# Edge loop of a graph network: four ring places for gathered rows, an earlier arrival signal, and ScalarE's rel moved directly behind the relu

### What does this kernel compute?

```python
src, dst = (edge_index[0], edge_index[1])
msg_in = jnp.concatenate([x[src], x[dst], edge_attr], axis=-1)
h = jax.nn.relu(msg_in @ W_msg1 + b_msg1)
messages = h @ W_msg2 + b_msg2
aggregated = jax.ops.segment_sum(messages, dst, num_segments=x.shape[0])
...
```

### What does the change do?

The ring of gathered rows gets a fourth place. GpSimd signals the arrival of chunk c-1 after the second gather of chunk c instead of after the fourth. On ScalarE `lay_out` is split in two: `lay_rel`, with the register load of the chunk number ahead of it, comes directly behind the relu, and `lay_attr` stays behind the sums.

```diff
-RING = 3
+RING = 4
...
                 for q in range(ET):
                     nc.gpsimd.indirect_dma_start(...).then_inc(landed[c % 2], 16)
-                if c:
-                    pool.wait_ge(landed[(c - 1) % 2], 16 * ET * ((c - 1) // 2 + 1))
-                    pool.sem_inc(p_ready, 1)
+                    if c and q == 1:
+                        pool.wait_ge(landed[(c - 1) % 2], 16 * ET * ((c - 1) // 2 + 1))
+                        pool.sem_inc(p_ready, 1)
...
-            def lay_out(k, u, i):
-                b, f, j = u % 2, u % V, u // V
+            def lay_rel(k, u):
+                b, c = u % 2, chunks[u]
+                nc.scalar.activation(rel[b][:], keep["ab"][:, bass.ds(c, 1), :].squeeze(1), ACT.Identity, bias=keep["far"][:, bass.ds(k, 1)]).then_inc(rel_ready, 1)
+
+            def lay_attr(k, u, i):
+                f, j = u % V, u // V
                 c = chunks[u]
-                nc.scalar.activation(rel[b][:], keep["ab"][:, bass.ds(c, 1), :].squeeze(1), ACT.Identity, bias=keep["far"][:, bass.ds(k, 1)]).then_inc(rel_ready, 1)
...
                 nc.scalar.activation(msg[f][:, :, 17:MW], msg[f][:, :, 17:MW], ACT.Relu).then_inc(relu_done, 1)
+                more = not (isinstance(k, int) and k + 2 >= STEPS)
+                last, first = chunks.get(u - 1), chunks.get((u - 1) // V * V)
+                if more:
+                    ahead_u = (u + 2) % U
+                    to = chunks[ahead_u] = chunk(act, k + 2)
+                    if ahead_u % V == 0:
+                        firsts[ahead_u // V] = to
+                    lay_rel(k + 2, ahead_u)
                 if u:
-                    take_sums(k - 1, u - 1, i, chunks[u - 1], chunks[(u - 1) // V * V])
+                    take_sums(k - 1, u - 1, i, last, first)
                 elif not (isinstance(k, int) and k == 0):
                     take_sums(k - 1, U - 1, i - 1, chunk(act, k - 1), chunk(act, k - V))
-                if not (isinstance(k, int) and k + 2 >= STEPS):
-                    ahead_u = (u + 2) % U
-                    to = chunk(act, k + 2)
...
-                        lay_out(k + 2, ahead_u, i)
...
-                        lay_out(k + 2, ahead_u, i + 1)
+                if more:
+                    lay_attr(k + 2, ahead_u, i if ahead_u >= 2 else i + 1)
```

More of the change, by code:

```diff
@@ L617, in body @@
                 nc.scalar.activation(msg[f][:, :, 17:MW], msg[f][:, :, 17:MW], ACT.Relu).then_inc(relu_done, 1)
+                more = not (isinstance(k, int) and k + 2 >= STEPS)
[6 more added lines that the diff above has]
+                    lay_rel(k + 2, ahead_u)
                 if u:
-                    take_sums(k - 1, u - 1, i, chunks[u - 1], chunks[(u - 1) // V * V])
+                    take_sums(k - 1, u - 1, i, last, first)
                 elif not (isinstance(k, int) and k == 0):
                     take_sums(k - 1, U - 1, i - 1, chunk(act, k - 1), chunk(act, k - V))
-                if not (isinstance(k, int) and k + 2 >= STEPS):
-                    ahead_u = (u + 2) % U
-                    to = chunk(act, k + 2)
[L625 to L628, removed]
-                        lay_out(k + 2, ahead_u, i)
-                    else:
-                        chunks[ahead_u] = to
-                        lay_out(k + 2, ahead_u, i + 1)
+                if more:
+                    lay_attr(k + 2, ahead_u, i if ahead_u >= 2 else i + 1)
                 for s in range(2):
@@ L638, in _ @@
             chunks[0] = firsts[0] = chunk(act, 0)
-            lay_out(0, 0, 0)
+            lay_rel(0, 0)
+            lay_attr(0, 0, 0)
             chunks[1] = chunk(act, 1)
-            lay_out(1, 1, 0)
+            lay_rel(1, 1)
+            lay_attr(1, 1, 0)
             steps(act, body)
```

### Where does the old version spend its time?

The page is one execution under the profiler, slowest core; times in us unless marked ns, Lnnn a source line. Parts: engine busy times, 40 slices in busy tenths (PEclk is TensorE's granted clock), DMA queues, the critical chain, the costliest instruction groups (busy, mean ns, idle before and its releaser), DMA issues. The chain is left out here.

```text
span 3930.9 us, 63875 instructions
## 1 busy us (share of the span) xinstructions
PE 2680.2 (68%) x16020; PEld 1852.6 (47%) x16021; DVE 2759.2 (70%) x5541; ACT 1869.3 (48%) x4426; POOL 1736.9 (44%) x1741
## 2 busy tenths in 40 slices
PE   2699999999999768999997792486134444443441
PEld 2455555555555436777765682475022222221221
DVE  4677777777777542222259897997898888988886
ACT  4455555555555552111111462265956666665331
POOL 0666667666666620000000004400067777777776
PEclk6899999999999878999999896798566676666665
DMA  5333333333333410000000000011011111111111
GB/s 141 94 85 88 85 90 85 85 89 85 89 84 84 93 39 8 1 1 1 1 13 19 24 14 19 20 30 34 18 11 16 33 17 17 33 16 17 15 16 15
DMA packets 213909, 169.36 MB, mean 43 GB/s; under 512 B 110645, under 2 KB 191430, under 8 KB 213244
## 3 DMA queue, kind: packets, MB, share of 16 engines
q1 hardware_dynamic: 147238, 89.87, 9.0%
q0 software_dynamic: 50688, 65.00, 8.8%
q10 hardware_dynamic: 15830, 12.65, 1.2%
HBM read 143.30 MB, written 24.08 MB: 43 GB/s over the span
## 5 line engine op out<-in xcount | busy, mean ns | idle before, releaser
L513 POOL DMA_INDIRECT B_pg<-P_rows,src x784 | 837.4, 1068 | 495.8 <-issue 251.8
L1806 POOL DMA_INDIRECT F_got<-head_rows,F_index x800 | 765.6, 957 | 653.7 <-DVE F_index L1950 373.1
L1823 PE MATMUL F_psK<-counts_T,ident 125*125 125x447 f16 (+1 forms) x700 | 347.7, 497 | 701.9 <-ACT F_key L1849 532.4
L550 DVE TENSOR_SCALAR B_hot_m<-iota_key,B_rel 128x626 f16<-128x626 f16 x1280 | 418.1, 389 | 310.9 <-ACT B_rel L590 310.0
L1823 PEld LDWEIGHTS F_psK<-counts_T,ident 125*125 125x125 f16 x700 | 129.9, 186 | 842.5 <-ACT F_key L1849 459.4
L675 PE MATMUL B_psC<-B_hot_m,B_hot_lo 128*128 128x325 f16 (+1 forms) x2560 | 418.8, 308 | 41.8 <-DVE B_hot_d L552 33.2
L1407 POOL PARTITION_ALL_REDUCE E_one<-E_one x1 | 0.4, 377 | 966.0 <-issue 966.0
L690 PE MATMUL B_psG<-B_msg,B_hot_d 128*25 128x145 f32 x2560 | 401.9, 302 | 0.4 <-ACT B_place L601 0.4
L1678 PE MATMUL E_psO<-ha,spare 125*125 125x129 f32 x2500 | 342.5, 286 | 52.4 <-DVE spare L1522 39.8
L1849 ACT COPY F_key<-F_psK 125x447 f32<-125x447 f32 (+1 forms) x700 | 313.9, 553 | 121.6 <-DVE F_found L1948 77.6
L1947 DVE MAX8 F_top<-F_key 125x8 f32<-125x3125 f32 x100 | 340.9, 3409 | 24.3 <-ACT F_key L1849 24.1
(11 more groups left out here) (330 smaller groups left out, 4550.9 us busy)
## 6 DMA issues: line engine op xcount, KB each, us to landing
B_place<-edge_targets SPq DMA_DIRECT2D x80, 300.0 KB
F_got<-head_rows,F_index POOLq DMA_INDIRECT x800
B_pg<-P_rows,src POOLq DMA_INDIRECT x784
B_attr<-in_edge_attr SPq DMA_DIRECT2D x80, 128.0 KB
B_hT<-feature_parts SPq DMA_DIRECT2D x320, 27.0 KB
F_row<-a_j SPq DMA_DIRECT2D x4, 1562.5 KB
B_qw<-Q_parts SPq DMA_DIRECT2D x240, 25.0 KB
E_row<-target_bounds SPq DMA_DIRECT2D x10, 546.9 KB
```

Of the source, the lines that this page charges most:

```text
L513: nc.gpsimd.indirect_dma_start(out=pg[:, c % RING, q, :], out_offset=None, in_=t["P"], in_offset=bass.IndirectOffsetOnAxis(ap=keep["src"][ ...
L550: last = v.tensor_scalar(hot_m[b][:, q, :], keep["iota_key"][:], rel[b][:, q:q + 1], None, ALU.is_equal)
L1806: nc.gpsimd.indirect_dma_start(out=got[G % 2][:, (T % GT) * TOP + i, :], out_offset=None, in_=t["tab"], in_offset=bass.IndirectOffsetOnAxi ...
L1823: nc.tensor.matmul(psK[:, q, 0:w], keep["ident16"], CT[:, u * N + c:u * N + c + w], start=True, stop=False)
```

### What were the times without the change?

| what | value |
|---|---|
| time, median of 3 | 3927.25 us (3914.49 to 3927.87) |
| the profiled execution's own time | 3932.73 us |
| its span | 3930.9 us |
| granted TensorE clock, mean over the span | 0.830 |
| the edge loop: first to last `add` (L560) | 130.6 to 1348.7 us, 320 of them |
| VectorE's wait for `rel` ahead of L550, all of the loop | 310.0 us, 196 times |
| TensorE's wait for the counts' copy ahead of L683 | 57.7 us, 78 times |
| GpSimd's wait for `add` (a free place) ahead of L513 | 125.3 us, 90 times |
| VectorE's wait for GpSimd's arrival signal ahead of L560 | 6.0 us, 6 times |

### What did the forecast say?

The prediction took GpSimd to limit the edge loop, at about 1,100 us. It expected 1.25 us off each of 80 fourth steps, 100 us at most, less a quarter: 75 us, giving 3,852 us, range 3,818 to 3,902.

### Did it help?

The edit saved 1.7% of the run time.

| what | before | after |
|---|---|---|
| time, median of 4 runs each | 3926.57 us (3914.49 to 3927.87) | 3857.76 us (3844.45 to 3871.26) |
| the profiled execution's span | 3930.9 us | 3869.4 us |
| edge loop, first to last `add` (L560) | 1,218.1 us | 1,155.4 us |
| granted TensorE clock from 430 to 1030 us | 0.95 | 0.97 |

The ratio is 0.9829, 95% interval 0.9812 to 0.9846: 1.7% or 69 us faster. In the profiled executions the loop is 62.7 us shorter and the rest of the kernel differs by 1.2 us, so all of the gain is in the loop.

What follows compares the result with a forecast made beforehand.

Steps and rivals of the forecast that it cites:

- In the fourth steps: Edge loop, every fourth step: with rel directly behind the relu, 1.25 us go in each of 80, 100 us at most.
- 0.6 of each 1.04: Fourth steps: of TensorE's 1.04 us wait for the counts' copy about 0.6 go, as the store still stands ahead.
- GpSimd needs 1,089 us whatever the ring does: Edge loop: GpSimd's 837.4 us busy plus 251.8 us issue limit the gain; the loop can't get below about 1,100 us.
- The fourth place and the earlier signal take little by themselves: Edge loop's gathers: TensorE hardly waits for them, so both take little alone but absorb uneven chunks near GpSimd's floor.
- A quarter off for collisions with GpSimd and the clock: Edge loop's gain, 100 us at most: a quarter is taken off for these two, leaving 75 us.
- A fuller TensorE might be slowed by its clock: Edge loop: at a granted clock of 0.80 a 3.16 us step would take 3.95 us, the kernel ending near 3,970 us.

### Why was the prediction right in its time and wrong in a part of its reasons?

The time, 3857.76 us, lies 6 us from the forecast 3,852. **The main cause of the outcome is ScalarE's order**: with `rel` directly behind the relu and nothing else changed the kernel took 3813.14 us, 112 us less than before, and VectorE's wait for `rel` fell from 310.0 to 46.6 us. With GpSimd's changes alone it took 3931.31 us, against 3926.57 before. GpSimd's wait for a chunk's landing and its arrival signal, both moved from behind the fourth gather of the next chunk to behind the second, then give back about half of what was there to be had: with `rel` moved, four places and both left late the kernel took 3785.35 us (called the late variant below), and as changed 3857.76.

- *In the fourth steps, those with the store of the sums, ScalarE held up rel, VectorE and TensorE, and about 1.25 us of each would go, 100 us at most.* The mechanism was right, and in the late variant the 80 fourth steps are 100 us shorter in sum, counts to counts, 1.25 us each. The terms behind it were off both ways: all but 2.9 us of TensorE's 57.7 us of waits for the counts' copy went in the kernel after, not 0.6 of each 1.04 (ScalarE's idle stretch around the store fell from 2.13 to 0.90 us once rel and its register load came ahead of the store), and that wait was 0.72 us in the mean, not 1.04. That the sum of the fourth steps still came out is luck. What the sum left out is the step right behind a fourth one. In the kernel before 35 of these 80 steps took 4.78 us (median) at a mean granted clock of 0.64, the other 45 took 3.40 us at 1.00. In the late variant 4 of them took over 4 us, and that is another 50 us of the loop's 151.8 (1,218.1 to 1,066.3). The other half of the steps gained 1 us together.
- *GpSimd needs 1,089 us whatever the ring does, and the loop can't get below about 1,100.* This step failed. It took GpSimd's busy and issue time of the kernel before as fixed. GpSimd's gathers with all their gaps, start-up left out, filled 1,069 us in the late variant, whose loop took 1,066, and 1,162 us in the kernel after (899.0 + 373.5 - 110.1), whose loop took 1,155. What was taken for a floor moved with the moment of a wait and a signal.
- *The fourth place and the earlier signal take little by themselves, but absorb uneven chunks.* This failed for the signal: with its wait it costs 72 us. With both one gather later the kernel took 3807.53 us; with the wait early and the signal late, 3827.99 us. The landing wait behind the second gather stops GpSimd, which has no time to spare: its longer gaps there sum to 25.0 us. The larger part is longer gathers, 899.0 us against 830.4 in the late variant. In the kernel after, gathers above 1.05 us (265 of 784) spend on average 60% of their time beside VectorE's one-hot building (the four instructions at L550), those under 1.00 us 18%, by the timeline's start times and durations; with three of four of these instructions left out the gathers took 807.1 instead of 899.0 us, and 793.2 instead of 830.4 in the late variant. For the fourth place no gain is shown beyond doubt: 15 us with the early signal and 28 us with the late one go with it, with intervals that overlap or touch, and with three places GpSimd waited for one for 0.7 us in sum.
- *A quarter off for collisions with GpSimd and the clock, 75 us left.* 69 us were measured, but that the figures meet is luck, as two errors cancel: the gain was sized at 100 us and was 141 (3926.57 to 3785.35), and the loss was sized at 25 us and was 72. The clock, counted as a loss, was a gain.
- *A fuller TensorE might be slowed by its clock, down to 0.80 in the loop.* The clock went the other way: from 430 to 1030 us it was 0.95 before, 0.97 after and 0.99 in the late variant. Steps at a mean clock below 0.90 were 37 of 319 before, 29 after and 7 in the late variant.

The Trainium skill, "SBUF — State Buffer", section "Who interferes with whom", says that VectorE's `tensor_scalar` in a two-port mode and GpSimd share one pair of SBUF ports, that the second to issue blocks fully, and that a DMA issued by GpSimd then stalls for want of descriptors. The trace agrees in part: gathers of 2.30 and 2.77 us had L550 beside them. But in the late variant a gather took 0.95 us although it began while four L550 instructions ran, 0.54 us behind the first of them (1010.30 against 1009.76). In the timelines the length goes with the moment of the start. Of the gathers that began 0.40 to 0.45 us behind the first L550 of a step, all took over 1.05 us, 43 in the kernel after and 33 in the late variant, with means of 1.80 and 1.78 us. Of those that began 0.50 to 0.60 us behind it, 20 and 63, none did. Why the moment of GpSimd's wait and signal puts more gathers at the costly moments stays open.

### What carries over to other kernels?

Put what another engine needs early ahead of a store and of everything else that can wait in an in-order engine; here that one move was worth 112 us. A wait in the stream of the engine that sets the pace can cost more than its own length (with the wait alone early the kernel took 43 us more, with 5.9 us of longer gaps in the profiled execution): place it where its condition has long been met, and don't signal earlier than the consumer was seen to wait for it. When one change has several parts, time each alone, since a good total can hide a part that costs 72 us. And look at the step behind a stall too, not only at the stall.

### What did the runs show of the hardware?

GpSimd's indirect gathers of 128 rows are not of one length: the median is 947 ns in the kernel after, the longest 2,769 ns, and the mean moved from 1,012 to 1,150 ns over the variants while what they fetch stayed the same.

TensorE's granted clock rose as its pauses went. From 630 to 830 us, in the windows view (busy us and instructions of PE, PEld, DVE, ACT, POOL, then clock, DMA share, GB/s), the kernel after and then the late variant:

```profile
630.00:830.00 200.00, 183.87 (x1335) 121.53 (x1334) 152.26 (x447) 129.72 (x390) 153.22 (x138) 0.97 0.36 93
```

```profile
630.00:830.00 200.00, 197.00 (x1469) 132.95 (x1468) 168.32 (x490) 140.90 (x428) 153.99 (x152) 1.00 0.39 102
```

With 197.00 of 200 us busy the clock was 1.00, its 2.4 GHz level. The slow counts came after stalls: 2.07 us at 1026.89 before, behind waits of 1.04 and 0.37 us, and 2.23 us at 527.05 after, behind a wait of 2.85 us. In the same view the fourth step with these two waits, the step behind it and the one after that, in the kernel before:

```profile
1021.96:1026.89 4.93, 3.52 (x27) 2.17 (x24) 2.16 (x8) 2.49 (x8) 3.74 (x4) 1.00 0.29 69
1026.89:1031.67 4.78, 4.78 (x24) 2.92 (x25) 3.79 (x11) 2.13 (x8) 3.56 (x3) 0.64 0.13 35
1031.67:1034.83 3.16, 3.16 (x27) 2.20 (x25) 1.94 (x6) 2.26 (x8) 2.25 (x4) 1.00 0.62 167
```

In the step behind the waits TensorE is busy throughout, and the step takes 4.78 us at a clock of 0.64. There were 35 such steps; the fourth steps ahead of them held 1.02 us of waits for the counts' copy in the mean, those ahead of the 45 quick ones 0.49. So a removed wait gave back clock as well. The Trainium skill, "TensorE: Matmul & The Clock Gate", section "HAM oscillation — how this bites in real kernels", describes a TensorE that falls to the lower clock in its waits for data and starts the next work slow. The trace agrees in the slow start, but the clock was still 1.00 over the step with the waits and fell with the work behind them.
